# Longer loop bodies in a graph layer, and a node update written out in pairs with its layer norms inside

## The chip, the cores and the metric

The kernel runs on one core of one Trainium2 chip. The metric is device time in microseconds of one execution: 3402.02 us is the median of three before the change (3401.22 to 3403.98).

## The reference, cut to what matters

Four graph layers follow each other on 3125 nodes of 256 features and 50,000 edges sorted by their target; after each, the node features are normalised.

```python
edge_index = jnp.stack([src, dst])
x = _layernorm(x + _L0_gnn_ref(x, L0_gnn_weight, edge_weight1, src, dst, edge_type_16), axis=-1)
x = _layernorm(x + _L1_gnn_ref(x, edge_index, ...), axis=-1)
x = _layernorm(x + _L2_gnn_ref(x, edge_index, edge_attr_64, ...), axis=-1)
x = _layernorm(x + _L3_gnn_ref(x, edge_index, ...), axis=-1)
```

Layer 0 multiplies every node by 16 relation matrices, and sums for each target the rows that its edges pick, times the edge's weight. Layer 2 makes a message per edge with a two-stage perceptron, sums the messages by target, and updates the nodes:

```python
agg = jax.ops.segment_sum(m, dst, num_segments=h.shape[0])
h_upd = _mlp(jnp.concatenate([h, agg], axis=1), nW1, nb1, nW2, nb2)
return _layer_norm(h + h_upd, ln_gamma, ln_beta)
```

So after layer 2 two norms stand in a row: its own with gamma and beta, and the one over x plus its result.

## The kernel before, in words

Edges come in tiles of 128 and groups of four tiles (NG = 98 groups), nodes in windows of 128 (NW = 26, of which NL = 25 hold nodes). PE is the matmul engine, DVE, ACT and POOL work on vectors, SP issues transfers. Engines meet by semaphores only; each has its own queue, in the order of the code.

Layer 0's edge stage (layer0_edges) runs two things in one loop. POOL gathers the picked rows of each tile into a ring of eight (L799); ACT scales them (L835); PE adds up a tile's rows by target with a one-hot matrix (L899, near_hot from DVE, L992); ACT copies the four partial sums (L827); PE folds them into one window (L919, the fold matrix from DVE, L1002), and DVE adds the window to acc (L1042, and L1039 where a group reaches into the next window). Beside that it counts, for later use in layer 1, how often each node points at each other one: per group and for two half windows, DVE builds one-hot pairs for three tiles (L958, L960), PE multiplies them (L873, L883, L886) and ACT copies the counts out (L820, in a branch on a flag), which SP stores every fourth group, 800 KB at a time (L773). Where a half window has more than three tiles, a "few" step builds and multiplies two more (L978, L980, L879).

The loop body is written out for eight groups (TURN), twelve times (EIGHTS), with two groups left over (REST). DVE loads the group's plan word for two groups (L140) and two adjacency words for every group (L714); PE does the same. DVE copies the 12 keys of a group to a fixed place first (L945). The order on DVE within group u is: strays, fold(u), then keys, near, windows and few tiles of u + 1, then add(u).

Layer 2's stage of edges begins with SP's loads: two of weights, then start_loads (L1882 on, six weights and biases of the nodes), then the loop's own. Its stage of nodes (layer2_nodes) loops over 13 pairs of windows: ACT copies the sums and x of two windows (L1931, L1932), PE transposes the sums (L1979), ACT copies them back (L1937), PE multiplies them (L1986), DVE adds the bias times the in-degree (L1959), PE transposes x and this (L1992), ACT copies (L1942), PE multiplies to the hidden layer (L1998), ACT does the relu (L1948), PE the second matrix (L2004), and DVE adds bias and x (L1965, L1968). Each stage ends in a barrier of all engines. layer_norm follows twice, over all 26 windows: bn_stats (L667), small operations, a root on ACT (L708), and the elementwise passes (L692, L700 and L689); POOL adds beta to x (L650) in the first of them.

## Time and profile before

| | us |
|---|---|
| median of three runs | 3402.02 |
| the profiled execution | 3412.21 |
| its span, first to last instruction | 3410.7 |
| layer 0's edge loop | 410 to 1001 |
| layer 2's edges | 1661 to 2239 |
| layer 2's nodes | 2239 to 2463 |
| its two layer norms | 2464 to 2526 |

Over the span PE is busy 75%, DVE 51%, POOL 36%, ACT 28%. These shares mix stages with different limits, so the rows below are taken stage by stage. Times within a stage are counted from the first instruction of the span.

### The profile page before, as it was taken

The numbers are of one execution on the slowest core, as the hardware profiler recorded it, in microseconds if no ns is written. First come the engines' busy times: TensorE is split into PE (matmuls) and PEld (weight loads), VectorE is DVE, ScalarE is ACT, GpSimd is POOL, SyncE is SP. The second block draws the span as 40 slices with busy tenths as digits, with TensorE's granted clock in tenths as the row PEclk, the third lists the DMA queues.
The fourth block names the chain that finished last, engine by engine and source line by source line (L and its number), as shares of the span: only waits on it lengthen the run. The fifth ranks groups of instructions, "written<-read, shape, count | busy, mean of one in ns | idle before, by whom it ended". The sixth has DMA issues, their size and how long they took to land. (4 is left out here: it accounts for less than half of the span.)

```text
span 3410.7 us, 54868 instructions
## 1 busy us (share of the span) xinstructions
PE 2566.0 (75%) x11641; PEld 1234.7 (36%) x11701; DVE 1756.2 (51%) x4590; ACT 957.0 (28%) x2045; POOL 1227.3 (36%) x1194
## 2 busy tenths in 40 slices
PE   5999776676747999987699999989826954544440
PEld 2444322122214666653233333368722212222220
DVE  3444466666665122122288888811275757544437
ACT  1222255455533110002255555533300002111101
POOL 0000176666630000001267777600016204777760
PEclk9999866767678999998899999999968975555555
DMA  4443444434322222323588898800007533333321
GB/s 135 171 169 157 187 127 130 128 118 132 115 92 96 69 77 83 101 69 112 191 261 262 263 265 262 250 0 0 3 33 178 151 102 91 92 98 100 98 83 39
DMA packets 190097, 433.92 MB, mean 127 GB/s; under 512 B 50556, under 2 KB 90499, under 8 KB 186516
## 3 DMA queue, kind: packets, MB, share of 16 engines
q0 software_dynamic: 69056, 205.60, 20.8%
q1 hardware_dynamic: 109684, 163.93, 15.6%
q10 hardware_dynamic: 11104, 61.94, 4.5%
q14 instruction: 207, 1.70, 0.2%
q8 instruction: 46, 0.75, 0.1%
HBM read 332.09 MB, written 99.25 MB: 126 GB/s over the span
## 5 line engine op out<-in xcount | busy, mean ns | idle before, releaser
L1627 POOL DMA_INDIRECT l2e_from_src<-message_src_table,src x392 | 377.9, 964 | 273.9 <-POOLq L1623 103.4
L799 POOL DMA_INDIRECT l_ring<-relation_table,src_type x392 | 383.7, 979 | 188.1 <-ACT l_rows L835 109.1
L1801 PE MATMUL l2e_edge_sum<-l2e_w_mix,l2e_mix 128*128 128x512 f32 x776 | 361.7, 609 | 24.6 <-DMA l2e_w_mix<-message_dst_table 24.6
L390 PE MATMUL rel_pair<-rel_weights,rel_x_t 128*128 128x512 f32 x832 | 359.1, 595 | 22.8 <-DMA rel_x_t<-in_x_t 22.8
L2492 POOL DMA_INDIRECT l3a_near_ring<-attention_table,src x196 | 212.5, 1084 | 332.5 <-PE l3a_bank L2652 181.2
L1636 ACT ACTIVATE l2e_hidden<-l2e_hidden 128x512 f32<-128x512 f32 x392 | 242.2, 630 | 249.3 <-DVE l2e_hidden L1707 247.5
L1707 DVE TENSOR_TENSOR l2e_hidden<-l2e_edge_sum,l2e_from_src 128x512 f32<-128x512 f32 x392 | 255.8, 686 | 9.5 <-PE l2e_edge_sum L1801 3.8
L390 PEld LDWEIGHTS rel_pair<-rel_weights,rel_x_t 128*128 128x128 f32 x832 | 158.9, 191 | 222.3 <-issue 222.3
L1801 PEld LDWEIGHTS l2e_edge_sum<-l2e_w_mix,l2e_mix 128*128 128x128 f32 x776 | 140.7, 191 | 246.6 <-issue 151.6
L1498 POOL MEMSET acc<- 128x13312 f32 x1 | 11.2, 11191 | 561.1 <-POOLq L622 561.1
L2492 POOL DMA_INDIRECT acc<-attention_table,src x168 | 189.2, 1126 | 51.2 <-issue 51.2
L1354 PE MATMUL l_summed<-acc,l_few_counts 128*128 128x256 bf16 x600 | 165.8, 276 | 40.4 <-DVE acc L1186 31.9
L1353 PE MATMUL l_summed<-acc,l_few_counts 128*128 128x512 bf16 x567 | 194.0, 386 | 2.5 <-DMA l_few_counts<-adjacency_table 2.0
L960 DVE TENSOR_SCALAR l_dst_hot<-iota_h,l_keys 128x400 bf16<-128x400 f16 x588 | 193.9, 330 | 0.0
L2652 PE MATMUL l3a_bank<-l3a_slots,l3a_fold 128*128 128x264 f32 x196 | 121.7, 725 | 90.6 <-ACT l3a_slots L2539 52.2
L1353 PE MATMUL l_summed<-l_counts,l_few_counts 128*128 128x512 bf16 x574 | 189.5, 379 | 0.0
L873 PE MATMUL l_counted<-l_dst_hot,l_src_hot 128*128 128x400 bf16 x196 | 91.8, 468 | 110.6 <-issue 67.3
L835 ACT ACTIVATE l_rows<-l_ring,weight 128x256 f32<-128x256 f32 x392 | 167.8, 496 | 24.7 <-DMA l_ring<-relation_table,src_type 24.7
L820 ACT ACTIVATE l_counts<-l_counted 128x400 bf16<-128x400 f32 x196 | 98.5, 503 | 250.5 <-PE l_counted L886 246.1
L1354 PE MATMUL l_summed<-l_counts,l_few_counts 128*128 128x256 bf16 x600 | 163.6, 273 | 1.4
L958 DVE TENSOR_SCALAR l_src_hot<-iota_h,l_keys 128x128 bf16<-128x128 f16 x588 | 149.6, 254 | 0.0
L919 PE MATMUL l_total<-l_slots,l_fold 128*128 128x257 f32 x196 | 91.2, 556 | 76.9 <-ACT l_slots L827 50.4
(405 smaller groups left out, 4161.3 us busy)
## 6 DMA issues: line engine op xcount, KB each, us to landing
relation_table<-acc ACTq DMA_DIRECT2D x26, 2048.0 KB, 6.5
l_few_counts<-adjacency_table SPq DMA_DIRECT2D x50, 416.0 KB, 3.3
adjacency_table<-l_counts SPq DMA_DIRECT2D x25, 800.0 KB
l_few_counts<-adjacency_table SPq DMA_DIRECT2D x50, 384.0 KB, 3.9
l3a_row_bytes<-edge_byte_table SPq DMA_DIRECT2D x98, 192.0 KB, 3.5
l2e_dst_all<-dst_by_group_table SPq DMA_DIRECT2D x98, 128.0 KB, 4.4
l2e_mix<-in_edge_attr_t SPq DMA_DIRECT2D x98, 128.0 KB
l2e_w_mix<-message_dst_table SPq DMA_DIRECT2D x98, 128.0 KB
```

Of the source, the lines that this page charges most:

```text
L390: last = pe.matmul(banks[b][:], x_t[:, h, k, :], st.rel_weights[:, b, :, k, :], start=(k == 0), stop=(k == KC - 1))
L799: pool.indirect_dma_start(ring[:, t % RING, :], None, st.rel_rows, bass.IndirectOffsetOnAxis(ap=st.src_type[:, t:t + 1], axis=0)).then_inc ...
L835: act.activation(rows[:, k, 0:D], ring[:, k, :], ACT.Copy, scale=st.weight[:, bass.ds(g * GROUP + k % GROUP, 1)]).then_inc(scaled, 1)
L958: dve.tensor_scalar(src_hot[:, slot, v, :], st.iota_h[:, 0:P], keys[:, u % 2, h, 0, v:v + 1], None, ALU.is_equal)
L960: last = dve.tensor_scalar(dst_hot[:, slot, v, :], st.iota_h[:], keys[:, u % 2, h, 1, v:v + 1], None, ALU.is_equal)
L1353: pe.matmul(bank[:, 0:2 * D], edges, parts[:, 0:2 * D], start=(b == 0), stop=False)
L1354: pe.matmul(bank[:, 0:D], edges, parts[:, 2 * D:PARTS], start=False, stop=False)
L1627: pool.indirect_dma_start(from_src[:, k, :], None, st.src_rows, bass.IndirectOffsetOnAxis(ap=st.src[:, t:t + 1], axis=0)).then_inc(src_in[ ...
L1636: act.activation(hidden[:, k, :], hidden[:, k, :], ACT.Relu).then_inc(relued, 1)
L1707: dve.tensor_tensor(hidden[:, k, :], edge_sum[k % GROUP][:], from_src[:, k, :], ALU.add).then_inc(all_added, 1)
L1801: pe.matmul(edge_sum[k][:], mix[:, h, k * P:(k + 1) * P], w_mix[:, h, :], start=True, stop=True).then_inc(attr_summed, 1)
L2492: pool.indirect_dma_start(rings[g % LAPS][:, t % GROUP, :], None, st.gat_rows, bass.IndirectOffsetOnAxis(ap=st.src[:, t:t + 1], axis=0)).t ...
```

## The change

In layer 0 the body is written out for 24 groups (BODY), four times, with the same two groups left over. The two adjacency words per group go: the plan word of a group (still one load for two groups) gets a bit that says whether either half window needs few tiles, and only then four words are loaded (few_steps) with both first tiles, the number of earlier steps and the number of steps, the larger of both halves; each step then builds and multiplies for both halves. The keys are copied for eight groups at once. PE starts the counts of both halves before the one branch on few tiles. On ACT the branch on the flag stands once around two copies of the loop in place of once per half window.

In layer 2's nodes the loop is written out, 13 steps, the last of a single window (25 in all). PE transposes the sums and x straight from acc and x; ACT's copies of them go. POOL writes x plus the second bias and x plus beta into the two halves of the window's place in acc, once its sums are transposed. DVE adds the update to the first of them. The two layer norms of a pair are done on DVE (with two roots on ACT) between the message sum and the update of the next pair. gamma and beta are loaded with the other weights, at the start of layer 2's edges. The two separate layer_norm stages after layer 2 are gone.

```diff
-EIGHTS, REST = divmod(NG, TURN)
+BODY = 24
+BODIES, REST = divmod(NG, BODY)
...
+def layer0_plans(nc, eng, st, trip):
+
+
+    _, words = nc.values_load_multi_w_load_instructions(
+        st.plans[0:1, bass.ds(2 * trip, 2)], engines=[eng.engine],
+        skip_runtime_bounds_check_because="the fields are taken out of it before they are used")
+
...
+    return [(field(word, 0, 5, NW - 1), field(word, 5, 5, NW - 1), field(word, 10, 5, NW), field(word, 21, 1, 1)) for word in words]
...
+                of_group = plan_row[:].rearrange("a (g h) f -> a g h f", h=2)
+                link(dve.tensor_tensor(st.few_plan[:, :, 3], of_group[:, :, 0, 1], of_group[:, :, 1, 1], ALU.max))
+                dve.tensor_copy(st.few_plan[:, :, 0:2], of_group[:, :, :, 0])
...
+            def mark_plans():
+
+                link(dve.tensor_single_scalar(has_few[:], st.few_plan[:, :, 3], 1, ALU.min))
+                link(dve.tensor_single_scalar(has_few[:], has_few[:], 21, ALU.logical_shift_left))
+                link(dve.tensor_tensor(st.plans[:], st.plans[:], has_few[:], ALU.bitwise_or))
...
+def few_steps(nc, eng, st, group):
 
     _, words = nc.values_load_multi_w_load_instructions(
+        st.few_plan[0:1, bass.ds(group, 1), :].rearrange("a g f -> a (g f)"), engines=[eng.engine],
+        skip_runtime_bounds_check_because="the fields are masked before they are used")
+
...
+    most = -(-NT // FEW)
+    return (bounded(words[0], 511, 0, NT - VISITS), bounded(words[1], 511, 0, NT - VISITS),
+            bounded(words[2], 65535, 0, 65535), bounded(words[3], 255, 1, most))
...
-        keys = sb("keys", [P, 2, 2, 2, VISITS])
+        keys = sb("keys", [P, BODY // TURN, TURN, 2, 2, VISITS])
         src_hot, dst_hot = sb("src_hot", [P, 4, VISITS, P], BF16), sb("dst_hot", [P, 4, VISITS, COUNTS], BF16)
-        few_src, few_dst = sb("few_src", [P, FEW, P], BF16), sb("few_dst", [P, FEW, COUNTS], BF16)
+        few_src, few_dst = sb("few_src", [P, 2, FEW, P], BF16), sb("few_dst", [P, 2, FEW, COUNTS], BF16)
...
+            def groups(also_fp32):
+                scale(0, 0)
+                with act.Fori(0, BODIES) as it:
+                    for u in range(BODY):
+                        evacuate(it, u, also_fp32)
+                        take(it, u)
+                        scale(it + (u + 1) // BODY, (u + 1) % BODY)
...
+            with act.If(heavy < 1):
+                groups(False)
+            with act.If(heavy > 0):
+                groups(True)
...
+            def count(it, u, has_few):
+
+                g = BODY * it + u
+                slots_of = [2 * (u % 2) + h for h in range(2)]
+                for h in range(2):
+                    pe.wait_ge(hot_set, 2 * g + h + 1)
+                    pe.wait_ge(evacuated, 2 * g + h + 1)
+                    pe.matmul(counted[h][:, 0:COUNTS], src_hot[:, slots_of[h], 0, :], dst_hot[:, slots_of[h], 0, :],
+                              start=True, stop=False)
+                with pe.If(has_few > 0):
+                    _, _, before, few = few_steps(nc, pe, st, g)
                     with pe.Fori(0, few) as j:
                         pe.wait_ge(few_set, before + j + 1)
+                        for h in range(2):
+                            for i in range(FEW):
+                                last = pe.matmul(counted[h][:, 0:COUNTS], few_src[:, h, i, :], few_dst[:, h, i, :],
+                                                 start=False, stop=False)
                         last.then_inc(few_used, 1)
                     pe.sem_inc(turn, 1)
...
                     if u % 2 == 0:
-                        plans = message_plans(nc, pe, st, TURN // 2 * it + u // 2)
-                    windows = adjacency_plans(nc, pe, st, TURN * it + u)
-                    for h in range(2):
-                        count(it, u, h, windows[h])
+                        plans = layer0_plans(nc, pe, st, BODY // 2 * it + u // 2)
+                    count(it, u, plans[u % 2][3])
...
+                g = BODY * it + u
+                many = 4 * VISITS * TURN
+                dve.tensor_copy(keys[:, u // TURN, :, :, :, :].rearrange("p u h a v -> p (u h a v)"),
+                                each_key[:, bass.ds(4 * VISITS * g, many)]).then_inc(keys_set, 1)
...
+            def build_few(it, u):
+
+                g = BODY * it + u
+                *firsts, before, few = few_steps(nc, dve, st, g)
+                with dve.Fori(0, few) as j:
+                    dve.wait_ge(few_used, before + j + 1)
+                    dve.sem_inc(turn, 1)
+                    for h in range(2):
+                        for i in range(FEW):
+                            tile = nc.s_assert_within(firsts[h] + VISITS + FEW * j + i, 0, 2 * NT + FEW - 1,
+                                                      skip_runtime_bounds_check_because="the tables go on that far")
+                            dve.tensor_scalar(few_src[:, h, i, :], st.iota_h[:, 0:P], st.fine_start[:, bass.ds(2 * g + h, 1)],
+                                              st.src_key[:, bass.ds(tile, 1)], ALU.add, ALU.is_equal)
+                            last = dve.tensor_scalar(few_dst[:, h, i, :], st.iota_h[:], st.dst_key[:, bass.ds(tile, 1)], None,
+                                                     ALU.is_equal)
+                    last.then_inc(few_set, 1)
...
+            def build(it, u, plan):
+
+                if u % TURN == 0:
+                    fetch_keys(it, u)
+                build_near(it, u)
+                build_windows(it, u)
+                with dve.If(plan[3] > 0):
+                    build_few(it, u)
+                    dve.sem_inc(turn, 1)
+
             def groups(it, many, ahead):
+                plans = layer0_plans(nc, dve, st, BODY // 2 * it)
                 for u in range(many):
+                    plan = plans[u % 2]
+                    strays(it, u, plan)
                     build_fold(it, u)
                     if ahead or u + 1 < many:
+                        following = it + (u + 1) // BODY, (u + 1) % BODY
+                        if u % 2:
+                            plans = layer0_plans(nc, dve, st, BODY // 2 * it + (u + 1) // 2)
+                        build(*following, plans[(u + 1) % 2])
+                    add(it, u, plan)
+
+            build(0, 0, layer0_plans(nc, dve, st, 0)[0])
+            with dve.Fori(0, BODIES) as it:
+                groups(it, BODY, True)
+            groups(BODIES, REST, False)
...
+    gamma, beta = sb("gamma", [P, D]), sb("beta", [P, D])
...
+        sp.dma_start(gamma[:], ins["L2_ln_gamma"].partition_broadcast(P)).then_inc(loaded, 16)
+        sp.dma_start(beta[:], ins["L2_ln_beta"].partition_broadcast(P)).then_inc(loaded, 16)
...
+        @block.gpsimd
+        def _(pool):
+            pool.wait_ge(loaded, LOADS * 16)
+            for w in range(NL):
+                pool.wait_ge(turned_a, w + 1)
+                pool.tensor_tensor(updated(w), x_of(w), n_b2[:], ALU.add).then_inc(biased, 1)
+                pool.tensor_tensor(normed_plus_x(w), x_of(w), beta[:], ALU.add).then_inc(biased, 1)
...
+            def root(p, n):
+                act.wait_ge(var_set, 2 * p + n + 1)
+                act.activation(std[:, n, :], var[:, n, :], ACT.Sqrt).then_inc(rooted, 1)
+
+            for p in range(PAIRS):
...
+                for w in pair(p):
+                    if p and w == 2 * p:
+                        root(p - 1, 0)
...
                     last.then_inc(hidden_set, 1)
+                    if p and w == 2 * p:
+                        root(p - 1, 1)
+            root(PAIRS - 1, 0)
+            root(PAIRS - 1, 1)
...
+            def moments(p, n):
+
...
+                dve.tensor_single_scalar(var[:, n, :], var[:, n, :], EPS, ALU.add).then_inc(var_set, 1)
+                dve.wait_ge(rooted, 2 * p + n + 1)
+                link(dve.reciprocal(rstd[:, n, :], std[:, n, :]))
+
+            def norms(p):
+                dve.wait_ge(upd_set, pair(p)[-1] + 1)
+                for w in pair(p):
+                    last = dve.bn_stats(stats[:, 0, w % 2, :], updated(w))
+                link(last)
+                moments(p, 0)
+                for w in pair(p):
+                    last = dve.scalar_tensor_tensor(out=updated(w), in0=updated(w), scalar=mean[:, 0, w % 2:w % 2 + 1],
+                                                    in1=gamma[:], op0=ALU.subtract, op1=ALU.mult)
+                link(last)
+                for w in pair(p):
+                    last = dve.scalar_tensor_tensor(out=normed_plus_x(w), in0=updated(w), scalar=rstd[:, 0, w % 2:w % 2 + 1],
+                                                    in1=normed_plus_x(w), op0=ALU.mult, op1=ALU.add)
+                link(last)
+                for w in pair(p):
+                    last = dve.bn_stats(stats[:, 1, w % 2, :], normed_plus_x(w))
+                link(last)
+                moments(p, 1)
+                for w in pair(p):
+                    dve.tensor_scalar(x_of(w), normed_plus_x(w), mean[:, 1, w % 2:w % 2 + 1], rstd[:, 1, w % 2:w % 2 + 1],
+                                      ALU.subtract, ALU.mult).then_inc(normed, 1)
+
...
+            for p in range(PAIRS):
+                for w in pair(p):
+                    dve.wait_ge(agg_sum, w + 1)
+                    if w >= 2:
+                        dve.wait_ge(turned_b, w - 1)
+                    dve.scalar_tensor_tensor(out=agg[:, w % 2, :], in0=e_b2[:], scalar=st.in_edges[:, w:w + 1],
+                                             in1=outs[w % 2][:, 0:D], op0=ALU.mult, op1=ALU.add).then_inc(agg_set, 1)
+                if p:
+                    norms(p - 1)
+                for w in pair(p):
+                    dve.wait_ge(upd_sum, w + 1)
+                    dve.wait_ge(biased, 2 * w + 2)
+                    dve.tensor_tensor(updated(w), outs[w % 2][:, D:2 * D], updated(w), ALU.add).then_inc(upd_set, 1)
+            norms(PAIRS - 1)
...
+            for p in range(PAIRS):
+                for w in pair(p):
+                    h = w % 2
+                    if w >= 2:
+                        pe.wait_ge(sums_t_set, w - 1)
                     for k in range(HCH):
+                        last = pe.transpose(sums_turned[h][:, k * P:(k + 1) * P], sums_of(w)[:, k * P:(k + 1) * P], st.ident[:])
                     last.then_inc(turned_a, 1)
+                for w in pair(p):
+                    h = w % 2
+                    if w >= 2:
+                        pe.wait_ge(both_t_set, w - 1)
+                    for k in range(KC):
+                        pe.transpose(both_turned[h][:, k * P:(k + 1) * P], x_of(w)[:, k * P:(k + 1) * P], st.ident[:])
...
-    layer_norm(nc, st, "ln2_", st.acc, WIDE, out=st.acc, out_column=D, gamma_beta=(ins["L2_ln_gamma"], ins["L2_ln_beta"]))
-    layer_norm(nc, st, "ln3_", st.acc, WIDE, column=D)
```

## Rows read from the trace of the kernel before

**Rows 1.** Busy time by stage: microseconds, busy of each engine, granted clock, DMA.

```profile
410.00:1001.00 591.00, 396.66 (x1802) 123.58 (x1802) 390.55 (x1659) 296.20 (x686) 383.84 (x393) 0.67 0.40 122
2239.00:2463.00 224.00, 215.06 (x1456) 195.81 (x1456) 34.42 (x78) 80.90 (x208) 0.00 (x0) 0.98 0.00 0
2463.00:2507.00 44.00, 0.00 (x0) 0.00 (x0) 40.08 (x88) 0.23 (x1) 14.69 (x1) 0.52 0.02 6
```

**Rows 2.** Waits in layer 0's loop, 415 to 985: total, times, longest.

```profile
POOL l_ring L799 <- ACT l_rows L835: 108.8, 136, 4.1
DVE l_fold L1002 <- issue: 93.0, 57, 6.6
POOL l_ring L799 <- issue: 79.0, 255, 0.8
DVE l_keys L945 <- issue: 45.0, 93, 0.5
ACT l_rows L835 <- DMA l_ring<-relation_table,src_type: 24.7, 9, 19.0
```

**Rows 3.** Line L799, the gathers: nanoseconds least/median/most, first and last start.

```profile
L799 POOL DMA_INDIRECT l_ring<-relation_table,src_type x392: 940/946/1221, 414.9 to 985.0; - x196
```

**Rows 4.** Timeline of DVE at a turn: start, duration, what, idle before.

```profile
471.19 0.29 DVE L1002 TENSOR_TENSOR l_fold<-iota,l2g_slot_row 128x128 f32<-128x128 f32 x1 [5.67 <-issue]
```

**Rows 5.** Timeline of POOL after that turn.

```profile
478.59 0.94 POOL L799 DMA_INDIRECT l_ring<-relation_table,src_type  x1 [2.15 <-ACT l_rows L835]
```

**Rows 6.** Instruction queues, by DMA view: layer 0's loop, then layer 2's nodes.

```profile
q14 instruction: 114, 0.93, 0.5%
...
q8 instruction: 1, 0.02, 0.0%
```

**Rows 7.** Line L714, plan words: nanoseconds least/median/most on PE's queue.

```profile
L714 PEldq TENSOR_LOAD <-window_plans x98: 532/545/2025, 416.7 to 991.0; - x98
```

**Rows 8.** Groups of DVE instructions in layer 0: few tiles.

```profile
L978 DVE TENSOR_SCALAR l_few_src<-iota_h,fine_start,src_key 128x128 bf16<-128x128 f16 x30 | 10.5, 350 | 1.3 <-issue 1.3
```

**Rows 9.** Timeline of PE at 434 to 440, and that stretch's busy time.

```profile
434.32 1.08 PE L899 MATMUL l_slot_sum<-l_rows,l_near_hot 128*32 128x257 f32 x8
...
438.44 0.83 PE L886 MATMUL l_counted<-l_dst_hot,l_src_hot 128*128 128x400 bf16 x2
...
434.00:440.00 6.00, 5.42 (x28) 1.72 (x26) 4.18 (x20) 3.68 (x9) 4.48 (x6) 0.50 0.36 98
```

**Rows 10.** Timeline of layer 2's nodes: the first start and a pair's two ends.

```profile
2239.64 0.63 ACT L1931 ACTIVATE l2n_sums<-acc 128x512 f32 x1 [12.11 <-PEq L1973]
2240.62 1.57 PEld L1979 LDWEIGHTS l2n_sums_turned<-ident,l2n_sums 128*128 128x128 f32 x8 [4.65 <-ACT l2n_both L1932]
...
2360.51 1.02 PEld L1979 LDWEIGHTS l2n_sums_turned<-ident,l2n_sums 128*128 128x128 f32 x8
...
2377.35 1.01 PEld L1979 LDWEIGHTS l2n_sums_turned<-ident,l2n_sums 128*128 128x128 f32 x8
```

**Rows 11.** Timeline of the two norms and layer 3's first matmul.

```profile
2464.65 8.59 DVE L667 BATCH_NORM_STATS2 ln_stats<-acc  x26 [1.51 <-PEq L2010]
2467.78 14.69 POOL L650 TENSOR_TENSOR acc<-x,ln_beta 128x6656 f32<-128x6656 f32 x1 [257.73 <-DMA ln_beta<-in_L_ln_beta]
2473.28 9.26 DVE L671 TENSOR_TENSOR ln_total<-ln_stats 128x26 f32<-128x26 f32 x1
...
2484.44 10.38 DVE L692 SCALAR_TENSOR_TENSOR acc<-acc,ln_mean,ln_gamma 128x256 f32 x26 [0.34 <-DVE ln_rstd L679]
...
2527.09 0.66 PE L2070 MATMUL l3n_turned<-ident,x 128*128 128x128 f32 x2 [65.18 <-SPq L622]
```

**Rows 12.** Timeline of the start of layer 2's edges.

```profile
1664.84 3.69 SPq L1887 DMA_DIRECT2D l2n_e_b<-in_L_eb  x1
...
1668.57 0.88 SPq L1888 DMA_DIRECT2D l2n_n_b<-in_L_nb  x1
...
1678.89 0.55 DVE L1666 TENSOR_SCALAR l2e_mix<-l2e_dst_all,l2g_group_low,span_node 64x512 f32<-64x512 f32 x1 [21.77 <-DMA l2e_dst_all<-dst_by_group_table]
```

More of the change, by code:

```diff
@@ L862, in _ @@
             pe.wait_ge(ones_set, 1)
-            def count(it, u, h, plan):
-                few, _ = plan
-                q = 2 * (TURN * it + u) + h
-                slot = 2 * (u % 2) + h
-                bank = counted[h]
-                pe.wait_ge(hot_set, q + 1)
-                pe.wait_ge(evacuated, q + 1)
-                pe.matmul(bank[:, 0:COUNTS], src_hot[:, slot, 0, :], dst_hot[:, slot, 0, :], start=True, stop=False)
-                with pe.If(few > 0):
-                    before = few_before(nc, pe, st, q)
+            def count(it, u, has_few):
[8 more added lines that the diff above has]
+                    _, _, before, few = few_steps(nc, pe, st, g)
@@ L880, in count @@
                         last.then_inc(few_used, 1)
                     pe.sem_inc(turn, 1)
-                place = FINE * (2 * (u % SLOT) + h)
-                pe.matmul(bank[:, bass.ds(FINE * (2 * it + u // SLOT), FINE)], st.ident_b[:], st.ident_b[:, place:place + FINE],
-                          start=False, stop=False)
-                for v in range(1, VISITS):
-                    last = pe.matmul(bank[:, 0:COUNTS], src_hot[:, slot, v, :], dst_hot[:, slot, v, :],
-                                     start=False, stop=(v == VISITS - 1))
@@ L888, in count @@
-                last.then_inc(built, 1)
+                for h in range(2):
+                    place = FINE * (2 * (u % SLOT) + h)
+                    pe.matmul(counted[h][:, bass.ds(BODY // SLOT * FINE * it + u // SLOT * FINE, FINE)], st.ident_b[:],
+                              st.ident_b[:, place:place + FINE], start=False, stop=False)
+                    for v in range(1, VISITS):
+                        last = pe.matmul(counted[h][:, 0:COUNTS], src_hot[:, slots_of[h], v, :], dst_hot[:, slots_of[h], v, :],
+                                         start=False, stop=(v == VISITS - 1))
+                    last.then_inc(built, 1)
@@ L1918, in layer2_nodes @@
-        x_added = sem("x_added")
-        LOADS = 6
-        block = ctx.enter_context(nc.Block())
+        e_w2, n_w1, n_w2, e_b2, n_b1, n_b2, gamma, beta, loaded = weights
+        sums_t, both_t = sb("sums_t", [P, 2, HCH, P]), sb("both_t", [P, 2, 2 * KC, P])
+        agg, hidden_t = sb("agg", [P, 2, D]), sb("hidden_t", [P, 2, HCH, P])
+        stats, mean, var, std, rstd = sb("stats", [P, 2, 2, 6]), sb("mean", [P, 2, 2]), sb("var", [P, 2, 2]), \
+            sb("std", [P, 2, 2]), sb("rstd", [P, 2, 2])
@@ L1952, in _ @@
+            root(PAIRS - 1, 1)
         @block.vector
         def _(dve):
[L1954 to L1968 removed]
+            done = [0]
@@ L1985, in _ @@
+                for w in pair(p):
+                    h = w % 2
+                    pe.wait_ge(sums_t_set, w + 1)
+                    if w >= 2:
+                        pe.wait_ge(upd_set, w - 1)
                     for k in range(HCH):
@@ L2000, in _ @@
                     last.then_inc(hidden_sum, 1)
-                for h in range(2):
-                    pe.wait_ge(hidden_set, 2 * it + h + 1)
+                for w in pair(p):
+                    h = w % 2
+                    pe.wait_ge(hidden_set, w + 1)
                     for k in range(HCH):
```

309 lines of the change are left out of this document (134 added, 175 removed).

## The prediction

> **What bounds the kernel now.** I read first the table of busy time by stage [rows 1]. Layer 0's edge loop takes 591 us and no engine is busy for more than 397 of them, so it is a chain, not one full engine. Layer 2's nodes are the opposite: PE is busy 215 of 224 us at a granted clock of 0.98. The 44 us after them, the first of two layer norms, hold no matmul at all. Next the waits inside layer 0 [rows 2]. The rows' scaling on ACT waits for a gather only 24.7 us in 9 waits, 19 of them the very first. POOL, which issues the gathers, is the one held back: it waits 108.8 us for ACT to free a slot of the ring. So the gathers are not what bounds the loop; they follow it. What they would allow is in their own row [rows 3]: 392 issues between 414.9 and 985.0, that is 570 us, at 0.946 us each. With the 0.30 us that stands between two of them (79.0 us over 255 "issue" waits [rows 2]) the pace is 1.25 us, 5.0 per group of four, and 391 x 1.25 = 489 us is the shortest that this stretch can be. Any gain in layer 0's loop thus ends at 570 - 489 = 81 us.
>
> Who sets the pace is DVE. It sits idle 93.0 us before its fold line L1002 and 45.0 before the key copy L945, both times on "issue", so for nothing but its own sequencer [rows 2]. The timeline shows where: at the turn from one loop body to the next (every 8 groups) the fold comes 5.67 us after the engine fell idle [rows 4]; such turns occur 11 times. POOL stood still only 2.15 us in consequence of this one [rows 5], since its ring holds two groups. The chip fetches 114 instruction packets, 0.93 MB, during layer 0 and one packet during the whole node loop of layer 2 [rows 6]: a body that must be fetched anew on each turn goes with those gaps, a resident one does not.
>
> The Trainium skill, "Runtime: NRT & Kernel Launch", section "Instruction fetch mechanics", says that an engine holds 512 instructions (PE 2048), fetches ahead only in sequence, and stalls at a taken branch that leaves what it holds. The packets agree.
>
> **Layer 0, part by part.**
> *Bodies of 24 groups*: three turns stay of eleven (the last body falls through into the rest). Eight turns less, 8 x 5.67 = 45 us less on DVE's chain. *Plan words*: one load per two groups on DVE and PE in place of three. L714 goes, 98 loads on each of the two; on PE they take 0.545 us in the median and up to 2.03 [rows 7]. On DVE they show as the 45.0 us before L945. One load per pair moves from before the fold to behind it, so half of L945's idle stays, about 22, and what is not turns of L1002's 93.0, 93 - 11 x 5.67 = 31, goes. *Keys*: 13 copies for 98, saving some 85 copies; each stands between fold and near, at most 0.2 us, some 15 us in all. *Few tiles*: 30 L978 operations are 15 steps of one window [rows 8]; each step now builds for both windows, two more pairs of compares, at 0.350 + 0.33 about 0.7 to 1.0 us a step, +10 to +15 us, and two more matmuls on PE. *ACT's branch per window* becomes one around the whole loop: ACT waits for others, so I take nothing; its jump over the unused copy at the end lies beside the last groups. Sum for DVE alone: 45 + 31 + 22 + 15 - 13 = 100 us off a loop of 573, leaving 473, under the 489 of the gathers. So the bound changes hands, and the 100 can't all come out.
>
> What is next late? PE with ACT's copy. From the start of a scatter to the end of the next group's last count, in a stretch granted 0.50 of the clock (1.2 GHz), I read 434.32 to 439.27, 4.95 us [rows 9]; that is the gathers' 5.0. At the full clock it is shorter, but the mean grant in this stage is 0.67 [rows 1]. Groups with a slow plan load (at the 800 KB stores, every fourth group), the 15 few steps and three turns will exceed 5.0; the ring of two groups hides part. I charge 6 us for the turns (a third of 17), 10 for stores (24 at 0.4) and 7 for few steps: 489 + 23 = 512. **Layer 0: -58 us, from -35 to -80.**
>
> By the sizes that the Trainium skill gives on that page, I estimate that the longer body no longer fits into what PE and ACT hold either, so that these two would stall at the three turns as well; no trace here shows it. Should PE's and ACT's stalls of a turn come one after DVE's and not beside it, 3 x 5.67 = 17 us more stand on the path, inside the range.
>
> **Transform.** Some ten small operations come or go on DVE among PE's matmuls; only the last visits are exposed, where one register operation each goes. I take 0, and two plan loads' worth (1.1 us) either way.
>
> **Layer 2's nodes and two norms.** Before, from the first node work at 2239.6 to layer 3's first matmul at 2527.1: 287.5 us [rows 10, 11]. A pair lasts 2377.35 - 2360.51 = 16.84 us, nearly all PE [rows 10]. The matmuls of a pair stay; ACT's copies of the sums and x go, but PE never waited for them in the steady state. Turning x early shortens the stretch between the message sum and the hidden matmuls by half of a window's four transposes, 0.24 us at most; the wait for DVE's agg of the second window stays. So 16.6 us a pair, at worst 16.84. From 2239.64 to 2360.51 [rows 10] lie seven pairs, 120.9 us; less six of 16.84 that leaves 19.8 for the first. PE begins at 2240.62, 1.0 later, after ACT's copies; without them 18.9. The 26th window falls away; the 25th alone has its stages one after the other: about 11.5 us to its last matmul (half a pair, 8.4, and four handovers of 0.6 to 1.1).
>
> The norms must fit under the next pair. From rows 11: statistics 8.59/26 = 0.33 each; from the end of L671 (2482.54) to L692 (2484.44) 1.9 us for the small operations and ACT's root; centring and scaling 10.38/26 = 0.40 each. For two windows: 0.75 + 1.9 + 0.9 + 0.9 + 0.75 + 1.9 + 0.75, and 1.2 for links, 9 us on DVE. They start after the second agg, 6 us into the pair, and end at 15.1, where the update sum of the first window falls due (15.2). This is close, but PE needs DVE's add only after the next pair's transposes, 1.5 us later. POOL's 14.69 us operation, which held DVE's 0.2 us L671 for 9.26 us [rows 11], becomes 50 of 14.69/26 = 0.57 us at the head of each pair, when DVE has nothing to do.
>
> Sum: 18.9 + 11 x 16.6 + 11.5, then the last norm, 9 us less the second window's share, about 8, and up to 1.5 behind norms of the pair before it; then 1 us of barrier: 223 us, or 226 at 16.84. **-63 us, from -40 to -68.**
>
> **Two more loads on SP.** gamma and beta join start_loads, ahead of the first load of layer 2's edges. The last of the present loads takes 0.88 us to issue, the one before 3.69, and everything waits for the load behind them (DVE idle 21.77 until 1678.89) [rows 12]. Two more: +1.8 to +7.4; I take **+2**, by the nearer row L1888, which is of the same shape.
>
> **The forecast.** -58 - 63 + 2 = -119 on the profiled 3412.2, which is 10 us above the median of 3402.0. I take the difference over: 3402 - 119 = **3283**.
>
> **Rivals.** *B: the gathers are the whole bound.* If a denser PE is granted a higher clock, layer 0 runs at 489 and little more: -79. 3402 - 79 - 63 + 2 = 3262. For it: only 4.95 us at half clock [rows 9]. Against: stores and few steps.
> *C: PE and ACT take DVE's place.* Then only the eight turns come out, less what the few steps add: -38. 3402 - 38 - 63 + 2 = 3303. For it: 0.67 of clock, PE's loads of up to 2.03 us [rows 1, 7].
> *D: the norms don't fit.* If the chain of root and small operations is 2 us longer, ACT's relu of the second window comes late and PE waits in each of 12 pairs: 24 us back. 3307. For it: only 1 to 2 us to spare above.
> *E: slower, by fetching.* Now DVE, PE and ACT stream layer 0. If the skips over unused blocks, two in each group on PE, found their targets not yet fetched, at half a turn's price (2.8 us) once per group, the pace is 7.8 us, 98 x 7.8 = 764 against 573: +191, so 3402 + 191 - 61 = 3532. It turns the sign from a pace of about 6.5 us (573/98 and 61/98), that is from a stall of 1.5 us per group. Against it: DVE streams now and its waits are at the turns, not in every group (L945's longest is 0.5 [rows 2]). The Trainium skill's page named above lets a taken branch stall only where it leaves what is held; these skips are short.
>
> **How the numbers follow.** Forecast 0.62, B 0.17, C 0.12, D 0.05, E 0.03; 0.01 that nothing measurable comes out. The range takes in B to D with the bounds of the terms: 3250 to 3315. Below 0.2% (7 us) a run can't tell a change of this kernel. Faster 0.95, same 0.01, slower 0.04.
>
> **What would show it.** Gathers: first to last some 512 us; if 570, layer 0's part is wrong. Waits of ACT's L835 for gathers should rise from 9 to many, and POOL's wait for ACT fall from 108.8 to about 30. Three DVE gaps of over 5 us before the fold in place of eleven. In layer 2 the pairs 16.6 us apart, no gap of PE before the relu's matmuls, the last x within 21 us of the last pair's start, and one stretch without PE of some 9 to 10 us in place of 64. The prediction fails if PE's own gaps grow inside the bodies, or if the norms push PE's next pair.

## The result, and the profile after

The changed kernel takes 3292.48 us (median of four, 3291.28 to 3293.34) against 3402.55 in the same session: a ratio of 0.9676 (95% interval 0.9659 to 0.9693), 110 us less. The forecast was 3283, 119 less, in a range of 3250 to 3315. The sign and the range held, and so in the main did both mechanisms; the gain was 9 us smaller than the forecast. Layer 0 fell short by 9 to 13 us (against the two profiles of the kernel before), the nodes and the two loads brought some 6 more than forecast, and the rest is that the first profile of before ran long.

The stages of the changed kernel: microseconds, busy of each engine, granted clock, DMA. Layer 0's loop, then layer 2's nodes with the norms, then what stands of the norms behind them (compare [rows 1]).

```profile
410.00:948.00 538.00, 370.33 (x1832) 132.49 (x1832) 386.47 (x1632) 297.80 (x686) 393.13 (x393) 0.73 0.44 135
2188.00:2402.00 214.00, 205.85 (x1400) 187.77 (x1400) 94.40 (x363) 62.01 (x174) 35.09 (x50) 0.99 0.00 1
2402.00:2409.00 7.00, 0.20 (x1) 0.23 (x2) 4.42 (x23) 0.41 (x2) 0.00 (x0) 0.64 0.00 0
```

PE's part of the nodes is as full as before (206 of 214 us), and the 65 us without a matmul are 7. In layer 0 the loop is 53 us shorter. PE's busy time falls from 396.7 to 370.3 us at a granted clock of 0.73 in place of 0.67, POOL's rises from 383.8 to 393.1, and DVE's and ACT's hardly move. The loop's waits (total, times, longest), which answer [rows 2], and the gathers' row, which answers [rows 3]:

```profile
ACT l_rows L860 <- DMA l_ring<-relation_table,src_type: 84.9, 74, 17.9
POOL l_ring L823 <- issue: 76.8, 252, 0.3
POOL l_ring L823 <- ACT l_rows L860: 52.5, 139, 2.4
DVE l_fold L1031 <- issue: 24.2, 31, 5.2
DVE l_keys L977 <- issue: 6.3, 12, 0.6
```

```profile
L823 POOL DMA_INDIRECT l_ring<-relation_table,src_type x392: 943/949/1416, 413.6 to 935.0; - x196
```

ACT now waits for gathers 74 times in place of 9, POOL for ACT 52.5 us in place of 108.8, and DVE's idle time before the fold and the key copy falls from 138 us to 30; its gaps before the fold at the turns are three, of 4.4, 4.2 and 5.2 us. The gathers take 521.4 us from first to last (570.1 before, 512 forecast).

All runs with POOL's gathers are read below by one row, POOL's group of gathers in the page's list of groups: busy time and mean in ns, then POOL's idle time before them and what ended it. Here it is for the kernel before and the changed one.

```profile
L799 POOL DMA_INDIRECT l_ring<-relation_table,src_type x392 | 383.7, 979 | 188.1 <-ACT l_rows L835 109.1 <-issue 79.0
```

```profile
L823 POOL DMA_INDIRECT l_ring<-relation_table,src_type x392 | 393.0, 1003 | 130.0 <-issue 77.5 <-ACT l_rows L860 52.5
```

About 119 us of the idle time is the 0.30 us between any two gathers (391 x 0.304; a later run has this and no stall). What exceeds it is stall: 69 us before, 11 after. But the mean of one gather is 0.979 and 1.003 us where the forecast reckoned with the median, 0.946.

Layer 2's nodes, the places that answer [rows 10] and [rows 11]: the first pair, the second and third, the single window, its update, the last x, layer 3's first matmul.

```profile
2188.50 1.53 PE L2093 MATMUL l2n_sums_turned<-ident,acc 128*128 128x128 f32 x8 [2.39 <-PEq L1590]
...
2206.74 1.04 PE L2093 MATMUL l2n_sums_turned<-ident,acc 128*128 128x128 f32 x8
...
2223.36 0.82 PE L2093 MATMUL l2n_sums_turned<-ident,acc 128*128 128x128 f32 x6
...
2389.55 0.60 PE L2093 MATMUL l2n_sums_turned<-ident,acc 128*128 128x128 f32 x4
...
2401.63 0.42 DVE L2080 TENSOR_TENSOR acc<-l2n_outs,acc 128x256 f32<-128x256 f32 x1 [1.02 <-PE l2n_outs L2131]
...
2406.93 0.41 DVE L2061 TENSOR_SCALAR x<-acc,l2n_mean,l2n_rstd 128x256 f32<-128x256 f32 x1
...
2408.80 0.66 PE L2195 MATMUL l3n_turned<-ident,x 128*128 128x128 f32 x2 [7.21 <-PEq L2137]
```

The first pair takes 18.24 us, the next eleven 16.62 each (182.81 / 11), the single window 12.0, and 7.2 follow without PE: 220.3 us, against 287.45 from the first node work before.

### The profile page after: what moved, and what is told of

Same layout as the page of the kernel before. It is cut to its first block and busy times, and to the rows that moved or that the text cites. A ratio compares the mean times of both kernels' runs of the same rounds, so it can differ in the third digit from the quotient of the medians.

```text
span 3289.8 us, 53353 instructions
## 1 busy us (share of the span) xinstructions
PE 2532.3 (77%) x11674; PEld 1234.3 (38%) x11675; DVE 1762.3 (54%) x4730; ACT 939.9 (29%) x2011; POOL 1257.8 (38%) x1243
## 5 line engine op out<-in xcount | busy, mean ns | idle before, releaser
L823 POOL DMA_INDIRECT l_ring<-relation_table,src_type x392 | 393.0, 1003 | 130.0 <-issue 77.5
L408 PE MATMUL rel_pair<-rel_weights,rel_x_t 128*128 128x512 f32 x832 | 360.3, 596 | 21.8 <-DMA rel_x_t<-in_x_t 21.8
L1386 PE MATMUL l_summed<-acc,l_few_counts 128*128 128x512 bf16 x600 | 203.5, 385 | 40.0 <-DVE acc L1219 31.3
L860 ACT ACTIVATE l_rows<-l_ring,weight 128x256 f32<-128x256 f32 x392 | 175.7, 499 | 85.4 <-DMA l_ring<-relation_table,src_type 84.9
L1386 PE MATMUL l_summed<-l_counts,l_few_counts 128*128 128x512 bf16 x600 | 196.6, 379 | 0.0
L437 ACT ACTIVATE acc<-rel_pair 128x512 f32<-128x512 f32 x104 | 62.1, 597 | 254.8 <-PE rel_pair L408 254.6
L902 PE MATMUL l_counted<-l_dst_hot,l_src_hot 128*128 128x400 bf16 x196 | 72.7, 417 | 80.4 <-DVE l_dst_hot L993 55.5
```

The costliest lines, as they stand in the source:

```text
L408: last = pe.matmul(banks[b][:], x_t[:, h, k, :], st.rel_weights[:, b, :, k, :], start=(k == 0), stop=(k == KC - 1))
L823: pool.indirect_dma_start(ring[:, t % RING, :], None, st.rel_rows, bass.IndirectOffsetOnAxis(ap=st.src_type[:, t:t + 1], axis=0)).then_inc ...
L860: act.activation(rows[:, k, 0:D], ring[:, k, :], ACT.Copy, scale=st.weight[:, bass.ds(g * GROUP + k % GROUP, 1)]).then_inc(scaled, 1)
L1386: pe.matmul(bank[:, 0:2 * D], edges, parts[:, 0:2 * D], start=(b == 0), stop=False)
```

## The experiments

Theory after the result: the loop of layer 0 had one bound, DVE, and now has two close together, POOL's gathers and the chain of PE, ACT and DVE. The rivals: the gathers alone, or the chain alone. Times stand beside runs of the kernel before in the same session, whose median lay between 3399.6 and 3408.1; ratios and profiles are compared, not times across sessions.

**The kernel before once more.**

> The kernel before, unchanged, profiled a second time. Its first profile spans 3410.7 us, some 10 us above the median, while the changed kernel's profile sits on its median; stage by stage the two profiles differ by 120.9 us, the medians by 110. Theory: the 10 us of surplus lie in layer 0's loop, whose stalls are irregular, so this profile spans about 3401 with its gathers' first-to-last stretch near 560 in place of 570.1. Rival: they lie elsewhere (layer 3, 883.6 before and 881.0 after), and the gathers take 570 again.

It ran in 3404.9 us, its span is 3403.4, and the gathers took 413.4 to 980.3 = 566.9 us. Of the 7.3 us less than in the first profile, 3.2 are in the gathers' stretch, 1.5 ahead of layer 0 and 3.0 in layer 3's edges (836.0 and 833.0 from its first gather to the end). So the theory holds only in part: the surplus was spread. It means that the forecast took its difference from a long execution, and part of that was not there to be gained.

**Each part alone.** The first of these two kernels has layer 2's functions of before, the second has layer 0 and the transform of before.

> Only the layer 0 part of the change (and what the transform writes for it). Theory: the two parts are independent, gathers first to last 521 as in the changed kernel, time 3402 - 43 = 3359 (3352 to 3364). Rival: the parts interact, and the times of the two single changes do not add up to the whole by more than 7 us.

> Only the part in layer 2's nodes and norms, with gamma and beta among the loads at the start of layer 2's edges. Theory: 287.4 us from the first node work to layer 3's first matmul become 220, and the two loads cost nothing (layer 2's edges 577.9 in both profiles): 3402 - 67 = 3335 (3332 to 3340). Rival: the loads cost their +2 to +7 and something else hid it in the whole: 3337 to 3342 with the first edge work later by as much.

3355.28 (ratio 0.9860, 0.9843 to 0.9876) and 3337.96 (0.9806, 0.9790 to 0.9822): -48 and -66 of 3402.5, together -114, the whole -110. Each is known to some 6 us either way, so the parts add up as far as this can tell. With layer 0 alone the gathers take 522.7 us; with the nodes alone the nodes take 220.1. The second time lies where the theory and its rival on the two loads overlap, so it says nothing on these.

**Bodies of 8 with the rest of the change; and the longer body with nothing else.**

```diff
-BODY = 24
+BODY = 8
...
-            with pe.Fori(0, EIGHTS) as it:
-                groups(it, TURN)
+            with pe.Fori(0, EIGHTS // 3) as third:
+                for c in range(3):
+                    groups(3 * third + c, TURN)
```

> The changed kernel with bodies of 8 groups again, so 12 of them with 11 turns, and plan words, keys for eight groups, few steps and the branch on ACT as changed (one wait before the key copy, for the one-hots of the group before, is added: under 0.3 us in 13 places). Theory (the gathers bound the changed loop, DVE has spare time between turns): of 8 more turns of 5.67 us the ring and DVE's spare time hide two thirds, gathers first to last 521 + 15 = 536, time 3307 (3300 to 3315). Rival 1 (the turns were the whole gain in layer 0): 565 and 3336. Rival 2 (the turns gained nothing, the plan words all): 521 and 3292.

> The kernel before with its body of 8 groups written out three times (four bodies of 24 on PE, DVE and ACT), and nothing else of the change: plan words, keys and few steps per group stay. The gathers' stretch was 567 to 570 before, 521 with all of layer 0's change, 532 with all but the longer body. Theory (a shared floor: the gathers allow no less than about 515, and either cut of DVE's chain alone goes most of the way down to it): DVE sheds 8 x 5.67 = 45 us, gathers 567 - 37 = 530 and time 3402 - 37 = 3365 (3360 to 3372). Rival (the parts simply add up, so that the longer body is worth what it was worth on top of the rest, 11 us): 556 and 3391.

3301.1 (0.9707, 0.9691 to 0.9724) and 3383.73 (0.9934, 0.9913 to 0.9955). Bodies of 8 with the rest, then the longer body alone:

```profile
L823 POOL DMA_INDIRECT l_ring<-relation_table,src_type x392 | 387.5, 989 | 146.5 <-issue 79.6 <-ACT l_rows L860 66.9
```

```profile
L799 POOL DMA_INDIRECT l_ring<-relation_table,src_type x392 | 385.9, 985 | 158.8 <-issue 82.6 <-ACT l_rows L835 76.2
```

The gathers take 532.4 and 543.1 us: the first theory held, the second did not. Against 566.9, plan words, keys, few steps and ACT's branch alone bring 34.5 us, the longer body alone 23.8, both together 45.5. They overlap, as a shared floor has it, but the longer body alone brought far less than the 37 that the theory gave. What the longer body adds is seen in PE's branch at its end (least, median and most in ns). First the changed kernel, then bodies of 8:

```profile
L963 PEldq COMPARE_BRANCH  x4: 76/5777/5837, 541.5 to 930.0; - x4
```

```profile
L963 PEldq COMPARE_BRANCH  x12: 76/208/218, 459.2 to 944.3; - x12
```

With bodies of 8 PE returns in 0.21 us and only DVE has its gap; with bodies of 24 PE too loses 5.8 us at each of three turns (4.2 to 6.2 in the kernel with the longer body alone, where the kernel before has 0.22). The instruction queues show it as well: over the loop, q8 brings 4 packets with bodies of 8 and the rest of the change, and 40 in the changed kernel (packets, MB, share), while q14 brings 103 and 108.

```profile
q8 instruction: 4, 0.07, 0.0%
```

```profile
q8 instruction: 40, 0.66, 0.5%
```

A turn of the kernel before on PE, the one of [rows 4]; then the first turn of the changed kernel, on PE, DVE and POOL:

```profile
471.58 1.20 PE L919 MATMUL l_total<-l_slots,l_fold 128*128 128x257 f32 x2 [1.81 <-issue]
```

```profile
548.32 0.83 PE L902 MATMUL l_counted<-l_dst_hot,l_src_hot 128*128 128x400 bf16 x2 [6.25 <-issue]
...
551.81 0.29 DVE L1031 TENSOR_TENSOR l_fold<-iota,l2g_slot_row 128x128 f32<-128x128 f32 x1 [4.38 <-issue]
...
554.43 0.70 PE L952 MATMUL l_total<-l_slots,l_fold 128*128 128x257 f32 x2 [0.66 <-ACT l_slots L852]
...
555.12 0.95 POOL L823 DMA_INDIRECT l_ring<-relation_table,src_type  x1 [2.40 <-ACT l_rows L860]
```

Before, PE's fold starts 0.4 us after DVE's at each of the 11 turns, and PE has stood idle for 1.8 to 3.2 us (the profile puts it to "issue", but the start follows DVE's fold every time): DVE's gap is on the path. In the changed kernel PE's fold behind each of the three turns waits 0.66 us, for ACT's copy, and no matmul of that group waits over 0.3 us for DVE. DVE's gap now lies beside PE's, and PE's is the one on the path. The turn costs PE more than the gap itself: behind the 6.25 us without a matmul the granted clock is 0.50 (1.2 GHz, 547.5 to 552.5), and the scatter takes 1.08 us there, where it took 0.64 just before the turn (0.92, 536 to 541.5). POOL goes on through the turn itself and stands still only some 11 us after PE's branch began, when its ring is full. The Trainium skill, "Runtime: NRT & Kernel Launch", section "Instruction fetch mechanics", gives PE four times the room of the other engines and lets a branch stall where its target is no longer held; the branch rows of both kernels agree with it.

**What bounds the changed loop.** Three kernels: DVE's wide operations cut to 16 columns, one gather of four left out, and a deeper ring.

```diff
-                        dve.tensor_scalar(src_hot[:, slot, v, :], st.iota_h[:, 0:P], keys[...], None, ALU.is_equal)
+                        dve.tensor_scalar(src_hot[:, slot, v, 0:16], st.iota_h[:, 0:16], keys[...], None, ALU.is_equal)
...
+                if t % GROUP == GROUP - 1:
+                    continue
...
-                if t >= RING:
-                    pool.wait_ge(scaled, t - RING + 1)
+                if t >= DEEP:
+                    pool.wait_ge(scaled, t - DEEP + 1)
```

> The changed kernel with DVE's one-hots for the counts only 16 columns wide in place of 128 and 400 (the rest of the tiles is zero from a fill at the start), so the counts are not computed; all waits and matmuls stay. In the changed kernel a gather lasts 1.003 us in the mean, 1.033 where one of these operations overlaps it and 0.96 where none does. Theory (POOL's own issue is the bound, lengthened by DVE's wide operations): mean 0.955, pace 1.26, gathers first to last 391 x 1.26 + 8 = 500, time 3272. Rival 1 (PE and ACT at half clock are the bound): 515 to 521, gathers short but waiting for ACT. Rival 2 (gathers last longer for another reason, the transfers): mean stays 1.00.

> The changed kernel with three gathers in place of four per group; the fourth tile's rows are zeros (its part of layer 0's sum is left out), scaled and scattered as before. Theory (POOL is the bound and the next is PE with ACT's copy, 4.95 us per group at half clock): the loop falls to 98 x 4.95 = 485 plus turns and few steps, 490 to 500, and POOL waits for ACT over 100 us. Rival (PE and ACT bound already): 515 to 521 as in the changed kernel.

> The changed kernel with a ring of 16 slots for the gathers in place of 8 (the second buffer of the flagged fp32 counts, unused with these inputs, goes to make room). Up to here layer 0's loop after the change shows two bounds close together: POOL's issues (501 with DVE's one-hots narrow, 521 as it is) and the chain of PE, ACT and DVE (508 with three gathers of four). POOL's waits for ACT are 52.5 us in 139, of which 139 x 0.30 are its own pace, so some 11 us are real. Theory: a deeper ring takes most of these 11 us back, time 3284 (3280 to 3287). Rival (the chain sets the end and POOL merely runs further ahead): within 3 us of the changed kernel.

The narrow one-hots gave 3270.07 (0.9605, 0.9588 to 0.9622), the three gathers 3285.28, the deeper ring 3294.29 (0.9667, 0.9653 to 0.9681). POOL's rows in that order:

```profile
L824 POOL DMA_INDIRECT l_ring<-relation_table,src_type x392 | 372.8, 951 | 130.3 <-issue 75.8 <-ACT l_rows L861 54.5
```

```profile
L827 POOL DMA_INDIRECT l_ring<-relation_table,src_type x294 | 293.0, 997 | 216.4 <-ACT l_rows L865 168.9 <-issue 47.5
```

```profile
L824 POOL DMA_INDIRECT l_ring<-relation_table,src_type x392 | 390.9, 997 | 127.8 <-issue 86.3 <-ACT l_rows L862 41.4
```

The first met the theory: mean 0.951 us, 501.4 us for the gathers. It takes work from DVE as well, though, so it doesn't tell POOL's pace from DVE's chain. The second missed: with a quarter of the gathers gone, and POOL waiting 169 us for ACT, the loop is only 8 us shorter. The last fold says so (least, median, most, first and last start), the changed kernel first:

```profile
L952 PE MATMUL l_total<-l_slots,l_fold x196: 380/484/797, 423.5 to 947.6; 128*128 128x257 f32 x196
```

```profile
L958 PE MATMUL l_total<-l_slots,l_fold x196: 380/484/797, 422.9 to 940.9; 128*128 128x257 f32 x196
```

From the first gather that is 534.0 and 526.4 us. So the chain alone, with its three turns, needs 526, not the 490 to 500 expected: less three branches of 5.1 us it takes some 5.2 us a group, not the 4.95 us of [rows 9]. The deeper ring gained nothing, against the theory: its gathers end 5 us earlier, its last fold comes at 537. What POOL loses after a turn the chain has lost already.

**No turn at all.** One body of 96 groups, run once, with the ring of 8 and of 16.

```diff
-BODY = 24
+BODY = 96
...
-        keys = sb("keys", [P, BODY // TURN, TURN, 2, 2, VISITS])
+        KEYS = 3
+        keys = sb("keys", [P, KEYS, TURN, 2, 2, VISITS])
```

> The changed kernel with layer 0's body written out for 96 groups, run once, so no turn at all; three buffers of keys in rotation as before. With bodies of 24, PE's branch at each of three turns takes 5.8 us (none does with bodies of 8, where DVE alone has a gap of some 5 us at 11 turns), 17.4 us in all. Theory (the ring covers most of a turn; POOL's groups after a turn take 7.1, 6.8 and 7.2 us in place of 5.2): 3 x 1.8 = 5 us less, 3287 (3284 to 3290). Rival 1 (PE's stalls lie on the path in full): 17 us less, 3275. Rival 2 (a body so long has to be fetched all along and slows every group): over 3295.

> Both together: bodies of 96 groups and the ring of 16 slots. Theory (stalls of the chain are of two kinds, turns and few steps or stores; the ring covers either): 3279 (3275 to 3284), less than the sum of the two gains if the deeper ring covers the turns anyway. Rival: no better than the better of the two single ones.

3279.12 (0.9620, 0.9607 to 0.9633) and 3277.98 (0.9617, 0.9603 to 0.9630): both faster than either kernel, and the deeper ring again adds nothing that can be measured. The first of the two:

```profile
L824 POOL DMA_INDIRECT l_ring<-relation_table,src_type x392 | 390.5, 996 | 119.8 <-issue 82.7 <-ACT l_rows L861 37.2
```

```profile
POOL l_ring L824 <- ACT l_rows L861: 37.2, 122, 0.3
```

```profile
L964 PEldq COMPARE_BRANCH  x1: 76/76/76, 916.5 to 916.5; - x1
```

No wait of POOL is longer than 0.3 us: there is no stall left among 392 gathers, and 508.6 us is POOL's own pace, 1.30 us each. The profile is 12.3 us shorter than the changed kernel's, the stretch of the gathers 12.8 and that to the last fold 14.6 (519.4); by the ratios the gain is 0.56%, some 19 us, known to 4 to 6 us either way on each. With the ring of 16 in both, bodies of 24 and of 96 ran in one session: 3294.29 and 3277.98, 16 us apart. The theory (5 us) is refuted and rival 1 (17) fits: three turns lay on the path nearly in full. Since the turns go from PE, ACT and DVE at once, no run parts PE's 5.8 us from DVE's gap; the waits behind the turns, above, put them to PE. In the body of 96 q8 and q14 still bring 34 and 80 packets, and PE's longest gap on "issue" is 0.7 us (425 to 915): in this loop the return costs, not the fetching. Nothing shows that a longer body is slower.

**POOL alone.** The body of 96 with the narrow one-hots; POOL now has no stall to lose, so only its own operations can change.

> The version with one body of 96 groups, and DVE's one-hots for the counts only 16 columns wide (so the counts are not computed). With bodies of 96, POOL's gathers follow each other without a single stall: 508.6 us first to last, 389.4 of them in the operations (0.996 each), the rest its 0.30 between two. Theory (POOL alone sets this loop, and the wide one-hots lengthen its operations): mean 0.951, pace 1.255, 391 x 1.255 = 491 first to last. Rival (the chain of PE, ACT and DVE is as long as POOL's work): 505 or more, with POOL waiting for ACT again.

3255.98 us, beside 3399.56 for the kernel before; the gathers take 411.6 to 903.4 = 491.8.

```profile
L825 POOL DMA_INDIRECT l_ring<-relation_table,src_type x392 | 373.6, 953 | 119.8 <-issue 77.5 <-ACT l_rows L862 42.4
```

The stretch is 16.8 us shorter and the gathers' busy time 16.9, with the idle time equal to the tenth. DVE's wide one-hots lengthen POOL's issues by 0.043 us in the mean, and without turns this is all that they cost in this stretch. The whole profile is 23.2 us shorter; the other 6 lie in other stages and are of the size in which layer 3, the same in every kernel here, differs from profile to profile (830.7 to 838.4 us). The Trainium skill, "SBUF — State Buffer", section "Who interferes with whom", says that DVE in its two-port modes, which operations of this kind (tensor_scalar) can enter, holds the ports that POOL needs to write a transfer's descriptors. These runs agree in the direction, at a far smaller price than that page's example, under "A bandwidth-pool intuition that's wrong", of 620 ns that become 3100; no run here shows that the ports are the reason.

**How much room the norms have.**

```diff
+                for _ in range(5):
+                    for w in pair(p):
+                        last = dve.bn_stats(stats[:, 1, w % 2, :], normed_plus_x(w))
+                    link(last)
```

> The changed kernel with the statistics of the second norm of each pair done six times over (five more times two at 0.37 us, 3.9 us of DVE in each pair, ahead of the second root). In the changed kernel the second root ends 1.9 us before the second relu begins (2218.23 and 2220.11) and DVE waits 2.6 us for the update sum. Theory: only what exceeds 1.9 us comes back, 2.0 us in each of 12 pairs, pairs 18.6 us apart in place of 16.62 and nodes 220.3 + 24 + 4 (the tail's own 2 x 2) = 246. Rival (DVE's add alone counts, which PE needs only after the next transposes): 0 in each pair, 225.

Pairs and the second root with the second relu, which it now holds up:

```profile
2205.20 1.04 PE L2097 MATMUL l2n_sums_turned<-ident,acc 128*128 128x128 f32 x8
...
2220.41 0.20 ACT L1988 ACTIVATE l2n_std<-l2n_var 128x2 f32<-128x2 f32 x1 [4.28 <-DVE l2n_var L2038]
2220.52 1.13 ACT L2010 ACTIVATE l2n_hidden_t<-l2n_hidden,l2n_n_b 128x128 f32<-128x128 f32 x4
...
2221.70 1.99 PE L2135 MATMUL l2n_outs<-l2n_n_w,l2n_hidden_t 128*128 128x256 f32 x8 [1.45 <-ACT l2n_hidden_t L2010]
...
2223.53 1.04 PE L2097 MATMUL l2n_sums_turned<-ident,acc 128*128 128x128 f32 x8
```

This pair lasts 18.33 us, the next 18.60, the nodes 244.2, and the time is 3317.32: near the theory's 246, and far from the rival's 225. 3.9 us more on DVE give 1.7 to 2.0 us more a pair: the spare time is 2 us, and it ends at the relu of the second window, where rival D had put it. In the changed kernel PE waits for a relu only once, 1.2 us, in the single window.

## Why the prediction was right, and where its sizes were off

*What bounds layer 0 before: right on DVE's turns, not parted on the word loads.* DVE's turns were on the path: PE's fold waits for DVE's at all 11, and the longer body alone shortens the gathers by 23.8 us although PE then has a stall of its own. The word loads went from DVE and PE in one edit, with the keys and ACT's branch (34.5 us together); PE's took up to 2.03 us [rows 7], so the share that is DVE's is not shown. POOL's stalls fell from 69 to 11 us.

*The floor of 489: wrong, by some 20 us.* The step was 391 x 1.25 with the median of a gather. A pace needs the mean, which was 0.979 in the kernel before already (383.7 / 392) and is 1.003 in the changed one; DVE's wide one-hots lengthen it, but why it rose between the two is not shown. 391 x 1.307 (1.003 + 0.304) = 511 is the changed kernel's floor; the body of 96 shows 508.6 as a fact. The forecast saw the row's median and not its tail, up to 1.22 us [rows 3].

*The 23 us on top: half of it, and in other parts.* I charged 6 for turns, 10 for stores and 7 for few steps. Without turns there is no stall at all, so stores and few steps by themselves cost nothing on the path. The turns cost 10 to 15: 10 us above the floor, 12.8 in the gathers' stretch and 14.6 to the last fold against the body of 96. Half of POOL's 10 us of stall come only 30 to 80 us behind a turn and vanish with the turns too. The 17 us of PE's stalls stood in the text as a possibility inside the range, if they came after DVE's and not beside; they come beside DVE's and are on the path even so, nearly in full. That price, and not a third of it, should have been in the sum.

*DVE's 100 us: not in doubt, but not to be had.* Idle time before the fold and the key copy fell by 108 us, and the loop by 46 to 49.

*Layer 0 together:* -58 forecast; -48.7 in the gathers against the first profile, -45.5 against the second.

*Nodes and norms: right, -63 forecast, -67 measured.* First pair 18.9 and 18.24, pairs 16.6 and 16.62, single window 11.5 and 12.0. The end was 10.5 (8 for the norm, 1.5 behind those of the pair before, 1 of barrier) and is 7.2: from the single window's add to its last x it is 5.7, and nothing stood in its way. All the norms of a pair took 7.0 us of DVE, not 9, so there was more room than the step said.

*gamma and beta: up to +2 at the place, nothing at the end.* The two loads and the start of layer 2's edges, which answers [rows 12]:

```profile
1617.52 1.85 SPq L1922 DMA_DIRECT2D l2n_n_b<-in_L_nb  x1
1619.42 1.03 SPq L1923 DMA_DIRECT2D l2n_gamma<-in_L_ln_gamma  x1
1620.49 0.48 SPq L1924 DMA_DIRECT2D l2n_beta<-in_L_ln_beta  x1
...
1630.01 0.55 DVE L1699 TENSOR_SCALAR l2e_mix<-l2e_dst_all,l2g_group_low,span_node 64x512 f32<-64x512 f32 x1 [23.98 <-DMA l2e_dst_all<-dst_by_group_table]
```

DVE waits 23.98 us in place of 21.77, 2.2 more in these two profiles; over all profiles it waits 22.3 to 24.3 us with the loads and 21.8 to 22.8 without. Yet from the first gather to the first node work this stage takes 577.9 us in both profiles. Other runs of it lie between 575 and 579 with and without these loads; whether the 2 us come back later or drown in that scatter is not settled.

*The carry from profile to median: wrong.* The profiles differ by 121 us, as forecast (119), the medians by 110. The first profile of before was 10 us over its median, and I took its difference over whole. The second one shows the surplus spread over stages, 3 us of it in the very stretch that was cut. That the profiles differ by so nearly the 119 us is luck: layer 0 gave 9 less, the nodes 4 and the loads 2 more, and 5 us lie outside both parts.

*The rivals.* B (gathers alone, 3262) is what the loop becomes without turns, at a floor 20 us higher than I gave it; the granted clock did rise, from 0.67 to 0.73 in the loop. C (PE and ACT take DVE's place) is half true: with bodies of 24 the chain alone needs 526 us, POOL's pace alone 519 (first gather to last fold, 932.6 - 413.2, in the body of 96), and both together 534. D has its place and its threshold, and the norms stay 2 us short of it. E (stalls at skips inside the body) did not come: with the body of 96 no wait of POOL is longer than 0.3 us.

## What to carry to other kernels

Reckon a pace from busy time over count, not from the median of one operation; and when one engine's cut lets another become the bound, look at what the first one's operations do to the second's. A longer body is not a smaller dose of the same cost: it may bring a stall to an engine that had none, here PE's 5.8 us a turn, and only no turn at all removed it. If the profiled execution lies off the median, its surplus may sit in the stretch that the change shortens, so take the difference as a share or profile again.

## What the runs showed of the hardware

PE's branch back takes 0.21 us with 8 groups in the body, and 4.2 to 6.2 us with 24 (5.8 in the changed kernel), over seven kernels; behind it the granted clock was 0.50. A loop written out once, 96 groups long, ran without any stall of POOL, while its instructions were fetched all along (114 packets). POOL's gather of 128 rows takes 0.95 us in the mean beside one-hots of 16 columns and 1.00 beside DVE's 16-bit one-hots 128 and 400 columns wide, with 0.30 us between two; nothing tried here shortened that interval.
